# Attention slots that begin with the scores, and GpSimd on three affines of the encoder

### Which function is being tuned?

```python
h = _ln(jax.nn.relu(x @ ew1 + eb1) @ ew2 + eb2, eg, ebeta)
qkv = h @ aiw + aib
q, k, v = jnp.split(qkv, 3, axis=-1)
q, k, v = (heads(q), heads(k), heads(v))
attn = jax.nn.softmax(jnp.einsum('bhqd,bhkd->bhqk', q, k) * SCALE, axis=-1)
o = jnp.einsum('bhqk,bhkd->bhqd', attn, v).transpose(0, 2, 1, 3).reshape(h.shape)
h = o @ aow + aob
hf = _lstm_dir(h, wif, whf, bf)
hb = _lstm_dir(h[:, ::-1], wibk, whbk, bbk)[:, ::-1]
...
```

### What was edited?

On TensorE, a slot now issues the scores first, then the weighing of slot u-3, then the first half of the turn of slot u-2; the first projection, the second half and the second projection follow as before. On VectorE, the eviction of the weighed values moves from behind the reciprocal to behind the subtraction of the max. The affine part of chunks 5, 6 and 7 moves from ScalarE's activation to a `tensor_scalar` of GpSimd (multiply, then add), behind its preparation of the encoder's weights and ahead of its clearing.

```diff
--- before.py
+++ after.py
@@ -602,15 +602,15 @@
                     pe.wait_ge(en[c].sem, en[c].after(e, "sqrt"))
                 for u in range(SCORE_SLOTS):
                     beside = slot_projections(u // PAIRS, u % PAIRS)
+                    scores(u)
+                    if u > LAG:
+                        weigh(u - LAG - 1)
                     if u >= LAG:
                         turn_probs(u - LAG, 0)
-                    scores(u)
                     for x in beside[:1]:
                         project(*x)
                     if u >= LAG:
                         turn_probs(u - LAG, 1)
-                    if u > LAG:
-                        weigh(u - LAG - 1)
                     for x in beside[1:]:
                         project(*x)
                 weigh(SCORE_SLOTS - LAG - 1)
@@ -894,14 +894,14 @@
                     dve.wait_ge(st.sem, st.after(part_slots, "max", u // SETS))
                     V.tensor_tensor(prob[u % PROBS][:, :, 0:T].rearrange("p (r g) t -> p r g t", r=4), scores4(),
                                     mx4.unsqueeze(3).broadcast_to([P, 4, 4, T]), ALU.subtract).then_inc(st.sem, 1)
+                    if u > LAG:
+                        keep_pair(u - LAG - 1)
                     for x in beside[:1]:
                         v_keep(*x)
                     dve.wait_ge(st.sem, st.after(part_slots, "exp", u // SETS))
                     V.tensor_reduce(tot[u % 2], prob[u % PROBS][:, :, 0:T], AX.X, ALU.add).then_inc(st.sem, 1)
                     dve.wait_ge(st.sem, st.after(part_slots, "total", u // SETS))
                     V.reciprocal(tot[u % 2], tot[u % 2]).then_inc(st.sem, 1)
-                    if u > LAG:
-                        keep_pair(u - LAG - 1)
                     for x in beside[1:]:
                         v_keep(*x)
 
@@ -1199,8 +1199,7 @@
 
                 for x in PROJECTIONS[:4]:
                     keep(*x)
-                for c in range(STREAMS, NCH):
-                    affine(c)
+                affine(STREAMS)
                 for x in PROJECTIONS[4:6]:
                     keep(*x)
                 act.wait_ge(v_cleared, e + 1)
@@ -1307,6 +1306,13 @@
                 G.tensor_tensor(w3, w3, rowsum[:, 4:6].unsqueeze(2).broadcast_to([P, 2, DF]),
                                 ALU.subtract).then_inc(enc_prep, 1)
 
+                for c in range(STREAMS + 1, NCH):
+                    pool.wait_ge(en[c].sem, en[c].after(e, "norm"))
+                    held(pool)
+                    for m in (0, 1):
+                        last = G.tensor_scalar(hid2[:, m, chunk(c)], tile(enc_x[c][0], m), enc["g"][:, m:m + 1],
+                                               enc["beta"][:, m:m + 1], ALU.mult, ALU.add)
+                    last.then_inc(en[c].sem, 1)
                 for c in S8:
                     pool.wait_ge(en[c].sem, en[c].before(e, 1))
                 held(pool)
```

### Where does the old version spend its time?

One profiled execution on the slowest core, in us unless ns is written; L12 is line 12 of the kernel. 1 busy time (PEld: TensorE's weight loads), 2 busy tenths in 40 slices (PEclk: granted clock), 3 DMA queues, 4 the chain that ended last, 5 costly groups with the idle time before them and its releaser, 6 DMA issues.

```text
span 3335.7 us, 59813 instructions
## 1 busy us (share of the span) xinstructions
PE 3075.2 (92%) x22856; PEld 1703.8 (51%) x22856; DVE 1804.1 (54%) x2803; ACT 1426.6 (43%) x2752; POOL 506.9 (15%) x969
## 2 busy tenths in 40 slices
PE   8639989999999999999999999999999898999996
PEld 4225653333795553333696553333597554333396
DVE  3675654444366764444356764444455764444455
ACT  2537542222467552222356653222356653222354
POOL 0010221111100221111100221111200222111100
PEclk9769999999998999999999999999999999999998
DMA  3001000000001001000001001000001000000000
GB/s 142 0 0 58 2 21 23 0 0 0 1 1 58 2 2 42 0 0 0 0 1 58 2 2 42 0 0 0 0 1 58 2 2 25 0 0 0 0 1 20
DMA packets 6878, 47.41 MB, mean 14 GB/s; under 512 B 673, under 2 KB 1321, under 8 KB 5033
## 3 DMA queue, kind: packets, MB, share of 16 engines
q1 hardware_dynamic: 6696, 44.83, 3.4%
HBM read 43.23 MB, written 1.61 MB: 13 GB/s over the span
## 4 chain that ended last, share of the span: by engine, by line
PE 83%; DVE 8%; ACT 6%; issue 2%; DMA 0%; POOL 0%; SPq 0%; DVEq 0%; POOLq 0%; ACTq 0%
PE ps L388 79%; PE ps L577 4%; DVE memory L731 2%; DVE memory L895 1%; DVE memory L893 1%; ACT memory L1183 1%; ACT memory L1172 1%; ACT memory L1057 0%; DVE memory L736 0%; ACT dec_sb L1172 0%; ACT memory L1192 0%; ACT L1051 0%; ACT memory L1051 0%; ACT memory L1152 0%; DMA mixed<-in_patches 0%
## 5 line engine op out<-in xcount | busy, mean ns | idle before, releaser
L388 PE MATMUL ps<-lstm_sb,hidden 128*64 128x512 f32 x6272 | 1379.3, 592 | 6.7 <-POOL hidden L1336 6.7
L388 PEld LDWEIGHTS ps<-lstm_sb,hidden 128*64 128x64 f32 x6272 | 443.4, 137 | 792.8 <-issue 682.4
L1219 ACT ACTIVATE hidden<-ps 128x512 f32<-128x512 f32 x196 | 117.0, 597 | 722.5 <-PE ps L388 718.4
L1320 POOL TENSOR_TENSOR memory<-memory 128x784 f32<-128x784 f32 x128 | 194.6, 1520 | 492.9 <-DVE memory L902 492.9
L1330 POOL COPY memory<-hidden 128x128 f32 (+1 forms) x196 | 80.6, 411 | 1204.3 <-DVE hidden L957 1204.3
L944 DVE TENSOR_TENSOR cell<-cell,hidden 128x256 f32<-128x256 f32 x196 | 83.2, 425 | 318.8 <-ACT hidden L1219 318.8
L932 DVE COPY ps<-bias 128x1024 f32<-128x1024 f32 x200 | 242.9, 1216 | 0.4
L388 PE MATMUL ps<-lstm_sb_rounded,hidden_rounded 128*128 128x392 f32 x768 | 228.1, 345 | 2.2 <-ACT memory L1051 2.2
L388 PE MATMUL ps<-hidden,enc_sb 128*128 128x392 f32 x512 | 205.6, 532 | 16.7 <-ACT vbd L1175 12.7
L1192 ACT ACTIVATE memory<-memory 128x784 f32<-128x784 f32 x128 | 111.7, 872 | 251.9 <-DVE memory L895 251.9
L577 PE MATMUL ps<-const_sb,memory 128*128 128x128 f32 x1024 | 168.8, 289 | 54.1 <-ACT memory L1183 53.5
(11 more groups left out here) (254 smaller groups left out, 4531.0 us busy)
## 6 DMA issues: line engine op xcount, KB each, us to landing
lstm_sb<-in_lstmw SPq DMA_DIRECT2D x4, 4096.0 KB, 13.0
dec_sb<-in_decw SPq DMA_DIRECT2D x4, 1926.5 KB, 7.0
memory<-in_patches SPq DMA_DIRECT2D x4, 1568.0 KB, 15.1
enc_sb<-in_encw SPq DMA_DIRECT2D x4, 1416.0 KB, 10.1
mixed<-in_patches SPq DMA_DIRECT2D x4, 784.0 KB, 15.8
bias<-in_lstmb SPq DMA_DIRECT2D x4, 512.0 KB, 13.7
out<-acc SPq DMA_DIRECT2D x1, 1568.0 KB, 5.1
lstm_sb<-in_tokw SPq DMA_DIRECT2D x1, 676.5 KB
```

What stands on the lines that cost most here:

```text
L388: return pe.matmul(o, l, r, start=start, stop=stop, **kw)
L1219: A(gate[:, 0:2 * DF], ps[:, 2 * par, :], ACT.Sigmoid).then_inc(gates, 1)
L1320: G.tensor_tensor(x, x, tot[u % 2].unsqueeze(2).broadcast_to([P, NH, T]), ALU.mult).then_inc(st.sem, 1)
```

### What were the times without the change?

| | us |
|---|---|
| median of 3 runs (range) | 3342.44 (3342.04 to 3342.86) |
| the profiled execution's own time | 3337.74 |
| its span | 3335.7 |
| TensorE matmul busy | 3075.2 (92%) |
| VectorE busy | 1804.1 (54%) |
| ScalarE busy | 1426.6 (43%) |
| GpSimd busy | 506.9 (15%) |
| mean granted TensorE clock | 0.953 of full speed |

### Did it help?

Change in run time: -1.5%.

| | before | after |
|---|---|---|
| median of 4 runs, us (range) | 3342.65 (3342.04 to 3343.31) | 3294.09 (3286.94 to 3300.34) |
| ratio after / before | | 0.9854, 95% interval 0.9827 to 0.9881 |
| span of the profiled execution, us | 3335.7 | 3284.7 |
| mean granted TensorE clock | 0.953 | 0.950 |

The kernel became 1.5% faster, 48.6 us by the medians; I had forecast 28. The runs after fell at two levels, 3287 to 3288 us (clock 0.950) and 3300 us (clock 0.946); the profiled execution is at the lower one.

A forecast was written before the change was run, and what follows sets the result against it. The prediction took TensorE as the bound in mid-attention and latency in the last four slots. Its terms summed to 7.6 us for each of 4 experts, 30 us; less a little for weight-load gaps, it predicted 3314 us, range 3302 to 3330.

The forecast's parts named there:

- TensorE's work fills every slot: Middle of the attention: four matmul groups and two projections were taken to fill TensorE's slot, except one hole per image chunk.
- one hole of 0.68 us per chunk: After the slot projecting k, the next first turn waits 0.68 us; all back for six chunks, 4.1 us per expert.
- new weight-load gaps between the scores and the weighing: On TensorE, between scores and weigh: a little taken off the 30 us gain for new gaps.
- The last chunk: Last four slots, latency-bound at 4.61 us spacing: VectorE's own work would set 4.03 us, about 2.5 us gained per expert.
- Moving the eviction of the weighed values on VectorE: Moving keep_pair into the wait for exp keeps it out of the last slots' loop; no size of its own.
- GpSimd's affines: Three affines moved to GpSimd before its 1.81 us clearing: hardly matters, counted as 0 us.
- shrinking by 1: Slots 3 and 4 of each expert: about 1 us gained per expert.

### Why was the prediction too small?

**The direction was right, the time outside the range.** The change took 48.6 us off (3342.65 to 3294.09 us, ratio 0.9854); I had forecast 28.

**The main cause of the outcome: putting the scores at the head of TensorE's slot cuts a closed chain of waits.** With this one move made in the kernel before, it took 3291.88 us against 3338.69 us on the same chip (ratio 0.9848, interval 0.9832 to 0.9865), as much as the whole change. All three moves of the order, without the affines, took 3283.64 us there. In the kernel before, each slot's first turn waited until ScalarE had evicted the turned half of the previous slot, that eviction stood behind exp and a projection's eviction on ScalarE, exp behind VectorE's max and subtraction, those behind the scores, and the scores behind that turn. One round of it took 5.08 us in a plain slot and 5.81 us in the slot of k. Timeline of the kernel before, from one slot's scores to the projection's eviction (the turned half's eviction and the next turn are the last rows further below):

```profile
1180.14 0.59 PE L388 MATMUL ps<-dec_sb 32*64 32x98 f32 x32
...
1180.84 0.97 DVE L893 TENSOR_REDUCE memory<-ps 128x16 f32<-128x784 f32 x1 [0.32 <-PE ps L388]
...
1181.85 0.97 DVE L895 TENSOR_TENSOR memory<-ps,memory 128x784 f32<-128x784 f32 x1
...
1182.86 0.87 ACT L1192 ACTIVATE memory<-memory 128x784 f32<-128x784 f32 x1 [1.89 <-DVE memory L895]
...
1183.63 0.56 ACT L1177 ACTIVATE mixed<-ps,enc_fixed 128x392 f32<-128x392 f32 x1
```

That the chain was what held the slots is shown from the other side too: with ScalarE's eviction of the turned half put ahead of the projection's eviction, and TensorE's order untouched, the kernel took 3316.56 us in one execution. In the second expert's six middle chunks this gave back 7.4 us (131.56 to 124.12) of the 9.0 us that the scores' move gave (131.56 to 122.58); the scores' move also took 1.8 us off the last slots, which the other did not.

**The step that failed: that TensorE's work fills every slot, with one hole of 0.68 us per chunk, after the slot of k.** The rows of TensorE's matmuls in a plain slot touch each other, and I took them for work. They are modelled, pipelined records, and a wait of this size doesn't show in them. What would have shown it is the start of the first turn, 0.05 us after the end of the eviction it needs. Timeline of the kernel before, the end of a plain slot:

```profile
1183.10 1.58 PE L388 MATMUL ps<-memory,enc_sb 128*128 128x392 f32 x4
...
1184.09 0.49 ACT L1183 ACTIVATE memory<-ps 128x392 f32<-128x392 f32 x1
1184.63 0.42 PEld L577 LDWEIGHTS ps<-const_sb,memory 128*128 128x128 f32 x4 [0.57 <-ACT memory L1183]
1184.63 0.66 PE L577 MATMUL ps<-const_sb,memory 128*128 128x128 f32 x4
```

The matmul row has no idle time (1183.10 and 1.58 make 1184.68), but its weight load waited 0.57 us for an eviction that ended at 1184.58. When only ScalarE's order was changed so that this eviction came sooner, the plain slot fell from 5.08 to 4.92 us and the chunk from 21.92 to 20.7: 1.22 us of waits per chunk, where I had counted 0.68. The hole itself was read rightly, and it is gone.

**The second step that failed had the wrong sign: I took off a little for new weight-load gaps between the scores and the weighing.** The chunk fell to 20.00 us, 0.7 below what the old order needs without its waits. In the old order TensorE goes from full-size matmuls to small tiles and back twice in a slot, in the new one once. With the weighing put behind the first turn in the changed kernel, which again makes it twice, the plain slot went from 4.68 back to 4.87 us and the chunk from 20.00 to 20.55. So one such round trip costs 0.19 us, on TensorE's own account, in three slots of four; the slot of v, whose projections are small tiles themselves, did not change. (The other 0.14 us of the chunk lie between two orders that both make the trip twice, and stay unexplained.) It shows in the start-to-start times: a projection between two turns takes 1.32 us, one between a turn and the scores 1.41 us, and one between the weighing and a turn 1.43 us. Behind a turn its first weight load starts 0.11 us ahead of its first matmul (1158.14 and 1158.25 us), in the kernel before the two start together behind the scores (both at 1180.66 us). That the hidden weight load is the reason fits the cost behind small tiles; it says nothing of the 0.09 us ahead of them, and neither was isolated. The Trainium skill, page "TensorE: Matmul & The Clock Gate", section "The mechanism", says that a weight load is pulled ahead of matmuls in flight when the row groups don't conflict or it targets the background weight buffer; the trace has a full-array load that starts beside a full-array turn (1158.14 us; the turn's row is 1157.76 and 0.66), where the row groups do conflict, so by that page it is the second case; no row shows the buffer itself.

Of the 12.06 us that the six middle chunks lost, the waits of the old order make 7.4 us and TensorE's own saving 4.1 (six times 0.69); the remaining 0.5 us lies in the first of them, whose first slot takes 4.15 us and not 4.68.

**The last chunk was sized well.** I gave 2.5 us per expert for its slots; they became 2.56 us shorter, at spacings of 4.10, 4.03 and 4.04 us (4.61, 4.70 and 5.42 before). I had called that VectorE's own work; it is VectorE's chain with 0.67 us of waiting for exp in it.

**Moving the eviction of the weighed values on VectorE was undervalued.** I had it do no more than keep that eviction (0.3 us) out of the loop of the last slots. With the scores and the weighing at the head of the slot it is a condition: with this eviction put back behind the reciprocal the changed kernel took 3331.14 us, in one execution, against 3286.94 to 3300.34 us. The weighing waits for the eviction of the slot before it, 18.7 us in total, and behind a wait of 1.79 us TensorE ran at the lower clock (granted 0.50, from 1098.20 to 1101.20 us). The slots account for 27.4 us of the 44.2 us between the two profiled spans; the rest lies outside them, and no run separates the waits from the clock there. In the kernel before, and with the scores alone moved, the weighing stood late in the slot, and the lists of TensorE's waits hold none for this eviction.

**GpSimd's affines: I counted 0 us for them; they cost some 2 us per expert, by a path that I had not seen.** In the changed kernel the second expert's slots take 151.03 us with them and 149.14 us with the affines back on ScalarE. Alone in the kernel before they made it 0.15% slower (3345.41 us; interval of the ratio 1.0005 to 1.0025). GpSimd took 0.66 us per operation, like ScalarE, and the clearing started 0.27 us after the last one; I had that. But ScalarE, free sooner, evicted v sooner, so that TensorE began the projection of the next q 0.98 us ahead of the clearing (1059.68 and 1060.66 us) and not 0.76 us behind it, as in the kernel before:

```profile
1078.09 4.57 PE L388 MATMUL ps<-hidden,enc_sb 128*128 128x392 f32 x8 [3.17 <-ACT vbd L1175]
```

In the changed kernel TensorE did it at full clock in 2.90 us, and then stood idle. The columns of these windows of the changed kernel are: stretch, its length, busy time of PE, PEld, DVE, ACT and POOL with instructions, granted clock, DMA share, GB/s:

```profile
1059.68:1062.60 2.92, 2.90 (x8) 1.43 (x8) 0.83 (x3) 0.02 (x1) 2.52 (x3) 1.00 0.00 0
1062.60:1065.30 2.70, 0.00 (x0) 0.00 (x0) 2.56 (x5) 1.34 (x2) 0.00 (x0) 0.94 0.00 0
1065.30:1072.10 6.80, 6.30 (x43) 3.23 (x43) 4.25 (x6) 3.86 (x6) 2.02 (x2) 0.52 0.00 0
```

TensorE was idle for 2.70 us and then ran at 0.52, nearly all of it at 1.2 GHz. The projection of k took 5.39 us there; with the affines back on ScalarE it took 2.90 us. Without them on GpSimd the q projection itself ran in the slow stretch (a granted clock of 0.62 over 4.51 us in the kernel before), but beside the clearing and the first softmax, where it held nothing up. That is why the first four slots grew by 1.09 us (18.27 to 19.36) instead of shrinking by 1; with the affines back on ScalarE they took 17.48 us, 0.79 less than before. The same page of the Trainium skill, section "What's actually happening", has the clock at 1.2 or 2.4 GHz by how busy the engine was; this trace agrees, 1.00 before the idle time and 0.52 behind it.

**The sum per expert**, second expert, from the first max to the last: forecast 4.1 + 2.5 + 1 = 7.6 us; measured 12.06 + 2.56 - 1.09 = 13.53 us. The four experts' slots make 56.4 us, and the profiled span fell by 51.0, since the stretches outside the slots grew by 5.4 us; but for the affines the same instructions run there, and why they took longer was not tested. Open too: which stretch makes the runs of the changed kernel differ by 13 us; only the lower level was profiled, and the clocks (0.950 and 0.946) say no more than that TensorE ran slower in the other. A hint: in the profiles of the other runs the stretch from VectorE's clearing behind an expert's attention to GpSimd's clearing of the next takes 586 to 587 us at a granted clock of 0.977 and close to 590 us at 0.971. That this makes the 13 us is not shown.

### What carries over to other kernels?

Touching matmul rows don't prove that TensorE is the limit: look whether an instruction on it always starts a few hundredths of a microsecond after the end of another engine's instruction, and follow that back; if it closes on itself within one slot, start the slot with the head of the chain. Group small-tile matmuls together, one round trip between small tiles and the full array instead of two. When a consumer moves ahead in one engine's order, move the step that frees its buffer ahead as well.

### What did the hardware show that I had not expected?

- A round trip of TensorE from full-array fp32 matmuls to small tiles (32-row scores or 32-column weighing) and back costs 0.19 us: 4.68 against 4.87 us per slot, with the same matmuls. It is paid about half on the way in and half on the way out.
- 1.79 us of waiting in a slot with little work was followed by a projection at 2.82 us instead of 1.48. Putting an eviction of 0.3 us late on another engine cost 31 to 44 us of the kernel, by waits and clock together (one execution).
- Earlier work can cost time: the q projection begun 0.98 us ahead of the clearing and not 0.76 us behind it left 2.70 us of idle time, and the k projection behind that took 5.39 us instead of 2.90.
